# A gated state-space and expert kernel on eight cores: the work in front of the scan reordered, states one pass ahead, the splitting of weights moved to GpSimd

## The chip, the cores and the metric

The kernel runs on the 8 cores of one Trainium2 chip. Every core runs the same program on its own rows and there is no exchange between cores. The metric is device time in microseconds of the slowest core. Three runs of the kernel before gave 85.37 to 85.66 us, median 85.54 us.

## The reference

Inputs are x (4 x 256 x 256), a context (4 x 256 x 128), two gates, and weights. Two blocks follow one another, each added to x with the tanh of its gate:

```
h  = silu(conv4(in_proj(context)))                 # 256 channels, 256 time steps
dt = softplus(dt_w @ (xw[:8] @ h) + dt_b);  B, C = xw[8:] @ h   # 16 states
state = state * exp(dt * A) + (dt * h) * B;  y = sum(state * C) + D * h
x  = x + tanh(g0) * y * silu(layernorm(x)^T)       # the scan block
w  = softmax of the 8 largest of 32 router logits
x  = x + tanh(g1) * sum_e w_e * down_e(silu(gate_e(n)) * up_e(n)),  n = layernorm(x)
```

The experts have 96 units each, all 32 are computed for every row, with the weight zero for those not chosen. Results are wanted at float32 accuracy.

## The kernel before

**Tiling.** A core has one sequence's half: T = 128 time steps of one of four batches, all 256 channels as H = 2 halves of 128 partitions. A core with the second half of a sequence also needs the state that the first half leaves. It computes the history's dt and u as well (columns 0 to 127, its own steps are 128 to 255); on a core with a first half these are multiplied to nothing by a flag (0 or 1).

**Front.** TensorE makes the in-projection (L817), the product of the two dt weights, Wc (L822, operands of 8 rows), the bias of dt (L825, operands of one row) and then dt's argument from u (L832). The four convolution taps are ScalarE's first one and VectorE's others (L598), u is made at L610. Softplus is written out in ScalarE functions (L429, L433, L438), VectorE steps (L620, L626, L633) and one addition on VectorE or GpSimd. The product of dt and u is du (GpSimd, L328). `keep_awake(bank, n)` (L809) issues n matmuls on zeros, 512 columns each, "fillers"; the constants FILL_... set n for each place.

**Scan.** 16 states are done in 8 steps of PAIR = 2. Step 0 runs over all 256 time steps on both halves (`full_drive`, `full_scan`). For steps 1 to 7 the history's effect is computed as a matmul instead: exponents (L899, a product of the sums of dt with diagonals of A), their exponential ET (ScalarE, L475), ET times du (GpSimd, L353 and L361, `leave` and `leave_both`), and a product with B (L909, `states`) that is added to the first column of the drive. VectorE does `drive` (L676), `scan` (L688) and `product` with C (L697), TensorE adds products into Y (L919, `add_products`). The rows of B and C are spread over the partitions by TensorE (L872, `b_rows`, `c_rows`). Decays of a core's own steps are ScalarE's (L481, `own_decay`). Diagonals of A come from GpSimd (L306).

**Norm.** Y is multiplied with silu(z) (L724), x is added, the layer norm gives xn (L734), which TensorE transposes (L975).

**Experts.** The 32 experts are 8 chunks of 4. Gate and up products (L998, L999, L1004) are made of float16 high and low parts: three products each. ScalarE writes the high part of a chunk's gate and up weights (L515, `split_high`) and of its down weights (L526, `split_high_down`); the low parts are differences: GpSimd has gate (L385), the up part of chunks 0 and 1 and all down parts (L391), VectorE has the up part from chunk 2 on (L768). VectorE weights the hidden units (L781), TensorE transposes them (L1013), ScalarE and VectorE split that too (L561, L792), and nine matmuls add it to the output (L1024). The chunks use buffers of the scan (ET, X, diagA, dA) when it is done with them.

**Order.** Each engine's program is one list written out by hand and executed in order; engines meet by semaphores (`wait_ge`, `then_inc`). Weights come by the sync engine's queue in a fixed order, the dt weights by ScalarE's. So an instruction that waits holds all behind it on its engine.

## Time and profile before

| | |
|---|---|
| Runs, median | 85.54 us |
| Profiled execution, span of its slowest core (7) | 83.5 us |
| Spans of the other cores | 80.0 to 83.3 us |
| TensorE busy (matmul / weight load) | 72.8 / 51.4 us |
| GpSimd, VectorE, ScalarE busy | 55.9, 55.0, 51.5 us |
| Chain that ended last | TensorE 50%, GpSimd 22%, VectorE 10%, ScalarE 6% |
| Moved by DMA | 10.62 MB, ended at about 36.5 us |

The profile is of one execution. Its span goes from the first to the last instruction; a run's time holds some 2 us more around it. Busy time of TensorE includes the fillers. The chain of waits goes back from the last instruction, each time to what released it. A line is that of kernel.py, often inside a helper that is called from many places; then the tile names and the times tell which call it is.

### The profile page before, as it was taken

Reading aid. Unit: us, or ns where it says so; the run is one execution under the profiler, and the core shown is the slowest. Engines: PE = TensorE matmul, PEld = TensorE weight load, DVE = VectorE, ACT = ScalarE, POOL = GpSimd, SP = SyncE. Lnnn points to the kernel's source line nnn. Section 1 sums busy time; section 2 is a strip of 40 time slices with the busy share of each in tenths; the row PEclk is TensorE's granted clock in tenths of the full one; section 3 lists DMA queues with packets and bytes.
Section 4 is the critical chain, followed back from the end, with each engine's and each line's share of the span. In section 5 each row is a group of like instructions: output and inputs, shape, how many; then the busy total and the mean of one; then the engine's idle time right before and its main releaser. Section 6 shows DMA issues by size and latency. Waiting matters only on the chain.

```text
span 83.5 us, 1358 instructions; the slowest of 8 cores (80.0 to 83.5 us)
## 1 busy us (share of the span) xinstructions
PE 72.8 (87%) x433; PEld 51.4 (62%) x433; DVE 55.0 (66%) x119; ACT 51.5 (62%) x105; POOL 55.9 (67%) x61
## 2 busy tenths in 40 slices
PE   5799999998899977999497998979996988979970
PEld 2157437793789967998494336547764656566840
DVE  1017950089986898998976736499987866852640
ACT  3244650493999977559992123999893959544500
POOL 2053693045839999756599990008999999999910
PEclk9999999999999999999965579999999999999999
DMA  2899999999999989920000000000000000000001
GB/s 34 160 243 233 280 315 336 318 309 331 350 342 368 326 304 333 348 77 4 0 8 0 0 0 0 0 0 0 0 0 8 0 0 0 0 0 0 0 0 63
DMA packets 2438, 10.62 MB, mean 127 GB/s; under 512 B 376, under 2 KB 888, under 8 KB 2176
## 3 DMA queue, kind: packets, MB, share of 16 engines
q1 hardware_dynamic: 2416, 10.52, 40.0%
q10 hardware_dynamic: 16, 0.02, 0.3%
q8 instruction: 3, 0.05, 0.2%
q14 instruction: 3, 0.02, 0.1%
HBM read 10.41 MB, written 0.13 MB: 126 GB/s over the span
## 4 chain that ended last, share of the span: by engine, by line
PE 50%; POOL 22%; DVE 10%; ACT 6%; issue 5%; DMA 4%; DVEq 0%
PE ps L809 12%; DVE X L688 6%; POOL X L385 6%; POOL ET L385 6%; PE ps L899 5%; POOL dA L391 5%; DMA pk<-first 4%; PE ps L909 4%; POOL diagA L391 4%; PE ps L1024 4%; PE ps L919 3%; PE ps L832 3%; PE ps L817 3%; PE ps L822 2%; DVE X L697 2%
## 5 line engine op out<-in xcount | busy, mean ns | idle before, releaser
L809 PE MATMUL ps<-zeros 128*128 128x512 bf16 x37 | 14.4, 533 | 0.9 <-POOL zeros L295 0.9
L385 POOL TENSOR_TENSOR early<-wgu,early 128x768 f16<-128x768 f32 x6 | 9.7, 1642 | 7.8 <-ACT early L515 7.8
L306 POOL TENSOR_TENSOR diagA<-ident,Aneg 128x256 f32<-128x256 f32 x14 | 8.2, 615 | 3.9 <-DVE Aneg L583 3.9
L781 DVE SCALAR_TENSOR_TENSOR softplus<-ps,we,softplus 128x96 f32<-128x96 f32 x32 | 7.9, 307 | 2.6 <-PE ps L1004 1.5
L688 DVE TENSOR_TENSOR_SCAN X<-dA,ps 128x512 f32<-128x512 f32 x7 | 8.5, 1217 | 1.5 <-PE ps L909 1.4
L361 POOL TENSOR_TENSOR ET<-ET,duT 128x512 f32<-128x512 f32 x6 | 7.6, 1273 | 2.0 <-ACT ET L475 2.0
L809 PEld LDWEIGHTS ps<-zeros 128*128 128x128 bf16 x37 | 4.5, 128 | 7.2 <-issue 5.5
L481 ACT ACTIVATE dA<-dt,Aneg 128x127 f32<-128x127 f32 x28 | 8.9, 389 | 0.0
L909 PEld LDWEIGHTS ps<-Bh,ET 128*128 128x128 f32 x56 | 7.6, 199 | 0.3
L792 DVE TENSOR_TENSOR hT<-ps,hT 128x384 f16<-128x384 f32 x8 | 4.4, 553 | 4.4 <-ACT hT L561 4.4
L391 POOL TENSOR_TENSOR dA<-wd,dA 128x768 f16<-128x768 f32 x4 | 7.3, 1821 | 0.0
L899 PE MATMUL ps<-diagA,tail 128*128 128x256 f32 x28 | 7.3, 382 | 0.0
L909 PE MATMUL ps<-Bh,ET 128*128 128x1 f32 x56 | 7.0, 245 | 0.0
L919 PE MATMUL ps<-ident,X 128*128 128x128 f32 x32 | 5.9, 316 | 1.0 <-DVE X L697 1.0
L555 ACT ACTIVATE softplus<-ps 128x384 f32<-128x384 f32 x8 | 3.9, 491 | 4.6 <-PE ps L1004 4.6
L391 POOL TENSOR_TENSOR diagA<-wd,diagA 128x768 f16<-128x768 f32 x4 | 6.6, 1638 | 0.0
L475 ACT ACTIVATE ET<-ps 128x512 f32<-128x512 f32 x7 | 4.2, 594 | 3.2 <-PE ps L899 3.0
L515 ACT ACTIVATE early<-wgu 128x1536 f16<-128x1536 f32 x4 | 5.9, 1475 | 0.0
L676 DVE TENSOR_TENSOR ps<-du,ps 128x512 f32<-128x512 f32 x7 | 4.8, 692 | 1.1 <-DVE X L688 0.5
L998 PE MATMUL ps<-early,xhi 128*128 128x384 f16 x16 | 5.2, 326 | 0.3 <-ACT xhi L544 0.3
L999 PE MATMUL ps<-early,xhi 128*128 128x384 f16 x16 | 5.2, 326 | 0.0
L919 PEld LDWEIGHTS ps<-ident,X 128*128 128x128 f32 x32 | 4.1, 163 | 1.8 <-DVE X L697 1.8
(155 smaller groups left out, 172.1 us busy)
## 6 DMA issues: line engine op xcount, KB each, us to landing
wgu<-w_gu SPq DMA_DIRECT2D x8, 768.0 KB, 17.6
wd<-w_dn SPq DMA_DIRECT2D x2, 1536.0 KB, 20.0
pk<-first SPq DMA_DIRECT2D x1, 280.0 KB, 3.5
xzs<-xz SPq DMA_DIRECT2D x1, 256.0 KB, 5.1
pk<-later SPq DMA_DIRECT2D x1, 193.0 KB, 4.4
xrs<-xr SPq DMA_DIRECT2D x1, 128.0 KB, 15.1
out<-softplus SPq DMA_DIRECT2D x1, 128.0 KB, 1.7
ident<-eye SPq DMA_DIRECT2D x1, 64.0 KB, 3.3
```

The source lines that it names most:

```text
L306: nc.gpsimd.tensor_tensor(diagA[:, h, i:i + PAIR, :], ident[:, :].unsqueeze(1).to_broadcast([P, PAIR, P]), Aneg[:, h * NS + PAIR * s:h * N ...
L361: nc.gpsimd.tensor_tensor(ET[:, s - 1, :, :, :], ET[:, s - 1, :, :, :], duT[:, :].rearrange("p (h d) -> p h d", h=H).unsqueeze(2).to_broad ...
L385: nc.gpsimd.tensor_tensor(lo.rearrange("p k c -> p (k c)"), wgu[:, c, w, :, :].rearrange("p k c -> p (k c)"), hi.rearrange("p k c -> p (k ...
L391: nc.gpsimd.tensor_tensor(wd_parts(c)[:, 1, :, :], wd[:, c * CM:(c + 1) * CM, :], wd_parts(c)[:, 0, :, :], ALU.subtract).then_inc(low_down, 1)
L481: ins = nc.scalar.activation(dA[:, n - PAIR, h, 1:], dt[:, h, T + 1:], ACT.Exp, scale=Aneg[:, h * NS + n:h * NS + n + 1])
L515: nc.scalar.activation(slot(c)[:, 0, :, :, :].rearrange("p w k c -> p (w k c)"), wgu[:, c, :, :, :].rearrange("p w k c -> p (w k c)"), ACT ...
L688: nc.vector.tensor_tensor_scan(X[:, n, :, :].rearrange("p k h t -> p (k h t)"), dA[:, n, :, :].rearrange("p k h t -> p (k h t)"), drives(s ...
L781: ins = nc.vector.scalar_tensor_tensor(hh[:, c % 2, units], U(c)[:, units], we[:, n:n + 1], sg[:, c % 2, units], ALU.mult, ALU.mult)
L809: ins = mm(ps[:, bank, :], zeros[:, :].to_broadcast([P, P]), zeros[:, :].to_broadcast([P, 512]), start=True, stop=True, skip_group_check=True)
L899: return mm(args(s)[:, h * PAIR * P:(h + 1) * PAIR * P], tail[:, h, :], diagA[:, h, i:i + PAIR, :].rearrange("p k d -> p (k d)"), start=Tr ...
L909: ins = mm(drives(s)[:, j * T:j * T + 1], ET[:, s - 1, h, k, :], Bh[:, n:n + 1], start=False, stop=True, skip_group_check=True)
L919: ins = mm(Y[:, h * P:(h + 1) * P], tile, ident[:, :], is_transpose=True, start=False, stop=True, skip_group_check=True)
```

## The change

- Start: 8 start fillers (6 before), 2 before the product for dt (8), 2 each at five waits of the norm (10 in one block), 3 (1) after the last two states; other counts as below. The dt weights' tile has 128 rows, cleared by VectorE before the DMA is issued.
- Convolution: VectorE does the last three taps of both halves; the statistics of z come after u; GpSimd normalises z later, between state factors.
- The flag: it is multiplied into the history's u once (`uh`), and no longer into B's history and into the decays at the cut. du is made in two pieces.
- Softplus: GpSimd adds the one for both halves; a buffer less.
- Scan: `states(s + 1)` is issued ahead of the products of step s, and exponents are three steps ahead. The high part of chunk 0 and its two low parts stand inside the loop.
- Experts: GpSimd makes all low parts of gate and up; chunks 0 to 3 are split before the experts start. Down products of chunks 0 and 1 (WHOLE = 2) take float32 operands, with no split of these weights. The gate product of a chunk is issued ahead of the transposes of the chunk two before it.

The diff, cut to what the prediction speaks of:

```diff
-FILL_START, FILL_CONV, FILL_U, FILL_SOFTPLUS, FILL_DT, FILL_STEP, FILL_NORM = 6, 8, 0, 4, 2, 1, 10
+FILL_START, FILL_CONV, FILL_U, FILL_SOFTPLUS, FILL_DT, FILL_STEP, FILL_NORM = 8, 2, 1, 2, 3, 3, 2
...
         ident = sb("ident", [P, P])
-        dtw = sb("dtw", [RANK, 3, DI])
+        dtw = sb("dtw", [P, 3, DI])
...
+            def one_plus(h):
+                pool.wait_ge(ev_done, h + 1)
+                nc.gpsimd.tensor_scalar(wv[:, h, :], ev[:, h, 0:L], 1.0, 1.0, ALU.add, ALU.mult).then_inc(wv_done, 1)
...
+                pool.wait_ge(uh_ready, 1)
+                nc.gpsimd.tensor_tensor(du[:, h, 0:T], dt[:, h, 0:T], uh[:, h, :], ALU.mult)
+                nc.gpsimd.tensor_tensor(du[:, h, T:], dt[:, h, T:], u[:, h, T:], ALU.mult).then_inc(du_ready, 1)
...
             pool.wait_ge(ident_in, 16)
...
-            diagonals(1)
...
-            nc.gpsimd.tensor_tensor(ch[:, 1, :], ch[:, 1, :], t1[:, :], ALU.add).then_inc(tap01_done, 1)
...
+            for s in range(1, 5):
+                diagonals(s)
+            pool.wait_ge(first_in, 16)
+            pool.wait_ge(u_ready, H)
+            nc.gpsimd.tensor_scalar(uh[:, :, :], u[:, :, 0:T], c1("flag"), None, ALU.mult).then_inc(uh_ready, 1)
+            diagonals(5)
+            one_plus(0)
+            one_plus(1)
             pool.wait_ge(pow_set, 1)
             pool.wait_ge(z_var, 1)
             nc.gpsimd.tensor_tensor(rs1[:, :], mv1[:, :, 1], minus_half[:, :], ALU.pow).then_inc(z_rstd, 1)
...
-            pool.wait_ge(ev_done, 2)
-            nc.gpsimd.tensor_scalar(wv[:, 1, :], ev[:, 1, 0:L], 1.0, 1.0, ALU.add, ALU.mult).then_inc(wv_second, 1)
             times_u(0)
             times_u(1)
...
-            pool.wait_ge(duT_kept, 1)
-            leave(1)
-            leave_both(2)
-            diagonals(5)
-            leave_both(3)
-            diagonals(6)
-            leave_both(4)
-            diagonals(7)
-            pool.wait_ge(z_sigmoid, 1)
-            pool.wait_ge(zn_ready, H)
-            nc.gpsimd.tensor_tensor(sz[:, :, :], zn[:, :, :], ez[:, :, :], ALU.mult).then_inc(sz_ready, 1)
-            for s in range(5, STEPS):
-                leave_both(s)
...
-            split_low(0, 0, low_gate)
-            split_low(0, 1, low_up_early)
-            split_low(1, 0, low_gate)
-            split_low(1, 1, low_up_early)
-            for c in range(CHUNKS):
+            diagonals(6)
+            pool.wait_ge(duT_kept, 1)
+            leave(1)
+            pool.wait_ge(later_in, 16)
+            nc.gpsimd.tensor_tensor(diagD[:, :, :], ident[:, :].unsqueeze(1).to_broadcast([P, H, P]),
+                                    c2("D").unsqueeze(2).to_broadcast([P, H, P]), ALU.mult).then_inc(diagD_ready, 1)
+            leave_both(2)
+            normal_z(0)
+            normal_z(1)
+            leave_both(3)
+            diagonals(7)
+            leave_both(4)
+            split_low(0, 0)
+            leave_both(5)
+            split_low(0, 1)
+            leave_both(6)
+            leave_both(7)
+            pool.wait_ge(z_sigmoid, 1)
+            pool.wait_ge(zn_ready, H)
+            nc.gpsimd.tensor_tensor(sz[:, :, :], zn[:, :, :], ez[:, :, :], ALU.mult).then_inc(sz_ready, 1)
+            split_low(1, 0)
+            split_low(1, 1)
+            split_low(2, 0)
+            split_low(2, 1)
+            split_low(3, 0)
+            split_low(3, 1)
+            for c in range(WHOLE, CHUNKS):
+                split_low_down(c)
                 if c + 2 < CHUNKS:
-                    split_low(c + 2, 0, low_gate)
-                split_low_down(c)
+                    split_low(c + 2, 0)
+                    split_low(c + 2, 1)
...
-            act.dma_start(dtw[:, :], dt_w).then_inc(dtw_in, 16)
+            act.wait_ge(dtw_clear, 1)
+            act.dma_start(dtw[0:RANK, :, :], dt_w).then_inc(dtw_in, 16)
...
-            nc.scalar.activation(t1[:, :], proj(1)[:, 1:1 + L], ACT.Copy,
-                                 scale=cwh[:, 1, 1:2]).then_inc(tap1_done, 1)
+            def half_tanh(h):
+                act.wait_ge(tap_done, (TAPS - 1) * (h + 1))
+                nc.scalar.activation(th(h), ch[:, h, :], ACT.Tanh).then_inc(th_done, 1)
+            half_tanh(0)
             act.wait_ge(Wc_ready, 1)
             nc.scalar.activation(WcT[:, :, :].rearrange("p k d -> p (k d)"), pWc, ACT.Copy).then_inc(Wc_kept, 1)
-            for h in range(H):
-                act.wait_ge(tap_done, (TAPS - 1, 2 * TAPS - 3)[h])
-                nc.scalar.activation(th(h), ch[:, h, :], ACT.Tanh).then_inc(th_done, 1)
+            half_tanh(1)
...
+            hist_decay(1)
+            own_decay(2)
+            own_decay(3)
+            hist_decay(2)
+            own_decay(4)
+            own_decay(5)
+            hist_decay(3)
+            own_decay(6)
+            own_decay(7)
+            hist_decay(4)
             split_high(0)
+            own_decay(8)
+            own_decay(9)
+            hist_decay(5)
+            act.wait_ge(zn_ready, H)
+            nc.scalar.activation(ez[:, :, :], zn[:, :, :], ACT.Exp, scale=-1.0).then_inc(ez_done, 1)
+            own_decay(10)
+            act.wait_ge(ez_done, 1)
+            nc.scalar.activation(ez[:, :, :], ez[:, :, :], ACT.Ln, bias=1.0).then_inc(ez_log, 1)
+            own_decay(11)
+            hist_decay(6)
+            act.wait_ge(ez_log, 1)
+            nc.scalar.activation(ez[:, :, :], ez[:, :, :], ACT.Exp, scale=-1.0).then_inc(z_sigmoid, 1)
+            own_decay(12)
+            own_decay(13)
+            hist_decay(7)
+            own_decay(14)
+            own_decay(15)
+            split_high(1)
+            split_high(2)
             act.wait_ge(tg_ready, 1)
             act.wait_ge(szT_psum, 1)
             nc.scalar.activation(szT[:, :], pszT, ACT.Identity, scale=tg[:, 0:1]).then_inc(szT_ready, 1)
-            split_high(1)
-            split_high_down(0)
-            split_high(2)
+            split_high(3)
...
             silu(0)
-            split_high_down(1)
+            split_high_down(2)
...
+            for h in range(H):
+                positive(h)
+                less(h)
+                add_log(h)
...
-            split_low(2)
             for c in range(CHUNKS):
                 if c + 1 < CHUNKS:
                     weighted(c + 1)
-                dve.wait_ge(hT_kept, c + 1)
-                nc.vector.tensor_tensor(hT[:, c % 2, 1, :], TP(c), hT[:, c % 2, 0, :], ALU.subtract).then_inc(hT_low, 1)
-                if c + 3 < CHUNKS:
-                    split_low(c + 3)
+                if c >= WHOLE:
+                    dve.wait_ge(hT_kept, c + 1)
+                    nc.vector.tensor_tensor(hT[:, c % 2, 1, :], TP(c), hT[:, c % 2, 0, :],
+                                            ALU.subtract).then_inc(hT_low, 1)
...
+            pe.wait_ge(ones_set, 1)
+            for h in range(H):
+                mm(pv(h), dtw[:, 2, h * P:(h + 1) * P], ones[:, :], start=True, stop=False)
...
             b_rows(0)
+            c_rows(0)
             b_rows(1)
-            for h in range(H):
-                ins = exponents(2, h)
-            ins.then_inc(args_ready, 1)
-            c_rows(0)
+            both_exponents(2)
+            states(1)
...
+            both_exponents(3)
             for s in range(1, STEPS):
-                if s + 2 < STEPS:
-                    for h in range(H):
-                        ins = exponents(s + 2, h)
-                    ins.then_inc(args_ready, 1)
-                states(s)
-                if s in (2, 4):
-                    b_rows(s // 2 + 1)
+                if s + 1 < STEPS:
+                    states(s + 1)
                 if s in (2, 4, 6):
                     c_rows(s // 2)
-                if s == 5:
+                if s in (1, 3):
+                    b_rows((s + 3) // 2)
+                if s + 3 < STEPS:
+                    both_exponents(s + 3)
+                if s == 6:
...
+            keep_awake(4, FILL_NORM)
+            pe.wait_ge(yz_ready, 1)
+            keep_awake(4, FILL_NORM)
+            pe.wait_ge(xp_ready, 1)
+            keep_awake(4, FILL_NORM)
+            pe.wait_ge(x_stats, 1)
+            keep_awake(4, FILL_NORM)
+            pe.wait_ge(x_log, 1)
...
+                if c < WHOLE:
+                    pe.wait_ge(wd_in[c * 2 // CHUNKS], 16)
+                    for i in range(CM):
+                        ins = mm(O, hT_whole(c)[:, i * P:(i + 1) * P], wd[:, c * CM + i, :], start=False, stop=True,
+                                 skip_group_check=True)
+                    ins.then_inc(down_done, 1)
+                    return
...
+                gate(c + 2)
+                if c == 0:
+                    pe.wait_ge(we_ready, 1)
+                    mm(O, zeros[:, :].to_broadcast([P, P]), zeros[:, :].to_broadcast([P, DI]), start=True, stop=True,
+                       skip_group_check=True)
                 hidden(c)
-                gate_up(c + 2)
+                up(c + 2)
```

## Rows read from the trace of the kernel before

**Rows 1.** The table of the cores.
```profile
core 2: 80.0 us, clock 0.954
...
core 7: 83.5 us, clock 0.957
```

**Rows 2.** Chain of waits of core 7: start us, us, what.
```profile
10.09 3.53 PE ps L809 x8
...
13.62 2.42 PE ps L832 x8
...
22.66 0.86 PE ps L899 x4
...
46.02 3.71 PE ps L809 x10
...
80.83 0.48 DVE softplus L798
```

**Rows 3.** Timeline of core 7's start: start us, us, engine, line, operation.
```profile
0.83 0.27 DVE L578 MEMSET ones<- 1x256 f32 x1 [0.83 <-PEq L1090]
...
4.29 2.09 PE L817 MATMUL ps<-pk 128*128 128x259 f32 x4 [0.67 <-DMA pk<-first]
...
8.94 0.99 DVE L598 SCALAR_TENSOR_TENSOR ch<-ps,cwh,ch 128x256 f32<-128x256 f32 x2
...
9.17 0.71 POOL L321 TENSOR_TENSOR rs<-mv,minus_half 128x2 f32<-128x2 f32 x1 [0.96 <-DVE mv L606]
...
9.85 0.96 DVE L610 SCALAR_TENSOR_TENSOR u<-ps,ch 128x256 f32<-128x256 f32 x2
...
15.65 0.38 ACT L429 ACTIVATE softplus<-ps 128x256 f32<-128x256 f32 x1 [3.99 <-PE ps L832]
...
27.35 1.22 DVE L688 TENSOR_TENSOR_SCAN X<-dA,ps 128x512 f32<-128x512 f32 x1 [1.01 <-PE ps L909]
```

**Rows 4.** Timeline of core 2, TensorE.
```profile
6.99 1.92 PE L809 MATMUL ps<-zeros 128*128 128x512 bf16 x8
...
10.42 1.97 PE L832 MATMUL ps<-u,WcT 128*128 128x256 f32 x8 [1.51 <-DVE u L610]
```

**Rows 5.** Groups by line, core 7: xcount, busy us, mean ns, idle before.
```profile
L688 DVE TENSOR_TENSOR_SCAN X<-dA,ps 128x512 f32<-128x512 f32 x7 | 8.5, 1217 | 1.5 <-PE ps L909 1.4
...
L481 ACT ACTIVATE dA<-dt,Aneg 128x127 f32<-128x127 f32 x28 | 8.9, 389 | 0.0
...
L361 POOL TENSOR_TENSOR ET<-ET,duT 128x512 f32<-128x512 f32 x6 | 7.6, 1273 | 2.0 <-ACT ET L475 2.0
...
L391 POOL TENSOR_TENSOR diagA<-wd,diagA 128x768 f16<-128x768 f32 x4 | 6.6, 1638 | 0.0
...
L676 DVE TENSOR_TENSOR ps<-du,ps 128x512 f32<-128x512 f32 x7 | 4.8, 692 | 1.1 <-DVE X L688 0.5
...
L697 DVE TENSOR_TENSOR X<-X,ps 128x512 f32<-128x512 f32 x6 | 4.1, 682 | 0.1
```

**Rows 6.** Busy by stretch: span, each engine's busy us, granted clock, DMA, GB/s.
```profile
42.00:42.50 0.50, 0.50 (x6) 0.50 (x5) 0.48 (x1) 0.50 (x2) 0.50 (x2) 0.70 0.00 0
```

**Rows 7.** Timeline of core 7, norm and experts.
```profile
40.50 8.04 POOL L385 TENSOR_TENSOR early<-wgu,early 128x768 f16<-128x768 f32 x5 [1.20 <-ACT early L515]
...
48.37 0.54 DVE L734 TENSOR_SCALAR xn<-ps,mv,rs 128x256 f32<-128x256 f32 x1 [0.73 <-ACT rs L541]
...
50.30 0.32 PE L998 MATMUL ps<-early,xhi 128*128 128x384 f16 x1 [0.35 <-ACT xhi L544]
...
55.21 0.94 DVE L768 TENSOR_TENSOR early<-wgu,early 128x768 f16<-128x768 f32 x1
...
57.29 1.48 ACT L515 ACTIVATE ET<-wgu 128x1536 f16<-128x1536 f32 x1
...
67.92 1.43 DVE L768 TENSOR_TENSOR X<-wgu,X 128x768 f16<-128x768 f32 x1
...
68.49 2.36 POOL L385 TENSOR_TENSOR X<-wgu,X 128x768 f16<-128x768 f32 x1
```

More of the change, by code:

```diff
@@ L174, in build @@
         pbc = ps[0:PARTS, 3, 0:T]
-        pBh = ps[:, 6, 0:NS]
+        pBh = ps[:, 3, T:T + NS]
         def pv(h):
@@ L900, in exponents, with both_exponents @@
                           diagA[:, h, i:i + PAIR, :].rearrange("p k d -> p (k d)"), start=True, stop=True)
+            def both_exponents(s):
+                for h in range(H):
+                    ins = exponents(s, h)
+                ins.then_inc(args_ready, 1)
             def states(s):
@@ new lines, in gate, with up, product_of @@
+                pe.wait_ge(high_done, c + 1)
+                pe.wait_ge(low_gate, c + 1)
+                product_of(c, 0, G(c), g_ready)
+            def up(c):
+                if c >= 2:
+                    pe.wait_ge(h_done, c - 1)
+                pe.wait_ge(low_up, c + 1)
+                product_of(c, 1, U(c), up_ready)
+            def product_of(c, w, bank, ready):
+                part = slot(c)
+                for k in range(H):
+                    pe.wait_ge((xhi0_ready, xhi1_ready)[k], 1)
+                    mm(bank, xhi[:, k, :], part[:, 0, w, k, :], start=(k == 0), stop=False)
+                    mm(bank, xhi[:, k, :], part[:, 1, w, k, :], start=False, stop=False)
+                if c == 0 and w == 0:
+                    logits()
+                for k in reversed(range(H)):
+                    pe.wait_ge(xlo_ready, 2 - k)
+                    ins = mm(bank, xlo[:, k, :], part[:, 0, w, k, :], start=False, stop=(k == 0))
+                ins.then_inc(ready, 1)
@@ L1026, in down @@
                 ins.then_inc(down_done, 1)
[L1028 to L1033 removed]
+            for c in range(2):
+                gate(c)
+                up(c)
+            for c in range(CHUNKS - 2):
+                gate(c + 2)
[3 more added lines that the diff above has]
+                       skip_group_check=True)
                 hidden(c)
[L1035 removed]
+                up(c + 2)
                 if c == CHUNKS - 3:
```

213 lines of the change are left out of this document (71 added, 142 removed).

## The prediction

> **What bounds the kernel now.** I read the table of the cores first. The slowest core sets the time, and here the cores differ although all run the same program: core 2 spans 80.0 us, core 7 83.5 us [rows 1]. The chain of waits says why. On core 7 it goes through eight filler matmuls (10.09 to 13.62) and only then into the product that makes dt's argument (L832) [rows 2]. But u, which L832 waits for, was complete on VectorE at 9.85 + 0.96 = 10.81 [rows 3]. So some 2.8 us are filler alone. These fillers start 3.53/8 = 0.44 us apart, the rate of 512 columns at 1.2 GHz. On core 2 the same eight take from 6.99 to 8.91, about 0.22 us each, the 2.4 GHz level, TensorE then idles 1.51 us for u, and L832 starts at 10.42 [rows 4]; that core stays ahead by the 3.5 us to its end. What TensorE did before: on core 7 the first fillers leave an idle 0.67 us before the first product at 4.29 [rows 3], and after that come matmuls of 8 rows and of one row.
>
> The middle is the scan. VectorE repeats scan, drive, product: 1.22 + 0.69 + 0.68 us with gaps under 0.05 [rows 5]. From the first scan at 27.35 [rows 3] the chain is mostly VectorE, with a stay at TensorE now and then. At 42.0 to 42.5 the granted clock falls (mean 0.70 [rows 6], so at about 42.2, to the 1.2 GHz level). The last products are added by 46.02, and ten more fillers hold TensorE to 49.73; with 3.71 us for ten they ran at 1.2 GHz nearly to the end [rows 2].
>
> The last stage (the experts) starts at 50.30, call it M, and ends 31.0 us later (80.83 + 0.48, [rows 2, 7]). Its chain is GpSimd splitting weights into high and low halves: two instructions a chunk, 2.36 and 1.64 us. The 2.36 is the form beside VectorE's own split, which is itself 0.94 alone and 1.43 beside GpSimd [rows 5, 7].
>
> **The change, part by part, on core 7.**
>
> *Start.* Eight start fillers instead of six end at 0.88 + 8 x 0.427 = 4.3, on the arrival of the first load (4.29), and the idle 0.67 is gone. The dt weights are padded with zeros to 128 rows, so the next matmuls fill the array's rows. I take it that the clock then rises by 5 us, as core 2 has it, where the idle time was shorter. The four first pieces end at 5.7 instead of 6.38, the eight after at 7.4, two fillers at 7.85. The zeroing is 768 elements a partition; the row at hand is 256 in 0.27 us [rows 3], so 0.8 us, before the DMA of these weights is issued. It is hidden: that DMA is issued at 1.7 instead of 0.72 and is wanted at 5.7. If it lands late, up to 0.5 us comes out of the idle time after the fillers.
>
> *Convolution.* All six taps now run on VectorE, at 0.50 each (0.99 for two [rows 3]), but the statistics of z no longer stand ahead of them. First tap at 6.0, last end at 9.05, u complete at 9.95 instead of 10.81. L832 starts at 9.55, when its first half is there, instead of 13.62. It has one filler (0.2) inside now, so the first absolute value is at 11.35, not 15.65 [rows 3]: 4.3 us earlier. TensorE's idle before it is 1.7 us, about the 1.51 over which core 2 kept its clock [rows 4].
>
> *Softplus to exponents.* GpSimd now adds the one for both halves, raises to the power -0.5 (0.71 us [rows 3]) ahead of the du products, and does each du in two pieces; VectorE loses one operation and the two cuts by the flag; TensorE has two fillers fewer and two more inside. Put in order, dt's second half comes 0.4 sooner after the first absolute value, and fillers eat it again. I take 7.0 us from absolute value to exponents as before (22.66 - 15.65, [rows 2, 3]); ends: 0.5 less, 0.7 more if the power delays du. Exponents at 18.3.
>
> *First state.* Before, the state product of step 1 stood behind the exponents of step 3. Now it follows those of step 2, and GpSimd starts its two multiplications when ET is there: states at 21.7, scan at 21.85, against 27.35. That is 3.55 us after the exponents instead of 4.7, and the lead is now 5.5.
>
> *Scan loop.* States one pass ahead. By VectorE the pass is 2.57 (1.22 + 0.69 + 0.68 less 0.02, the ops overlap). ScalarE needs per pass 0.60 + 1.26 (two decays, 28 in 8.9 us [rows 5]) and GpSimd 1.27 for the state factors [rows 5]; with the z work and the splits of chunk 0 placed between them (1.48, 2 x 1.61) they come 0.2 to 1 us before VectorE asks. The rows of C still follow the states on TensorE, in passes 2, 4 and 6, and cost 0.15, 0.4 and 0.25. Sum: five passes 12.85, the sixth 1.95, the last scan and two half products 2.0, waits 0.8: products end at 39.5, before 45.2. Lead 5.5 to 5.7.
>
> *Fillers at the end of the scan.* Three instead of one after steps 6 and 7. After the last exponents TensorE has little to do, and there the clock fell before, 3.8 us ahead of the sum (42.2 to 46.02); now I expect it at 37.5. At 2.4 GHz the six fillers end before the last product and the sum stands at 40.2. At 1.2 GHz throughout they push it to 42.2. I take 41.3 (one group at each level), against 46.02: lead 4.7.
>
> *Norm.* Ten fillers in one block become five pairs with waits. Before, they held TensorE to 49.73 while the normalised rows were ready at 48.37 + 0.54 = 48.91 [rows 7]. At 2.4 GHz the pairs hide in the chain of the norm and M is 3.55 after the sum; at 1.2 GHz ten of them last 4.27, and M is 4.7 after it; I take 3.9, so M = 45.2 (50.30 before, lead 5.1). Between 43.8 and 46.9 the clock decides.
>
> *Experts.* GpSimd alone splits, three instructions a chunk: 3 x 1.61 (five took 8.04 [rows 7]) = 4.83 instead of 2.36 + 1.6 = 3.93 [rows 7]. That is 0.9 us more for each of the four late chunks. Against it: chunks 0 to 3 are split ahead (two pieces in the loop, six from 37.1 to 46.8), and two of eight down splits are gone. ScalarE makes the high part of chunk 4 after it has copied the first hidden block. Before, it ran from 57.29 for 1.48 [rows 7], that is from M + 7.0; the split of chunk 3 stood ahead of the copy. That one is done early now, so the high part runs from about M + 6.6 to M + 8.1, and GpSimd has waited for it since 49.9 + 1.6, with its first down split done. Then eight gate and up splits and three down splits, 11 x 1.605 = 17.65: the last up split is ready at M + 25.75. Behind it: product 1.0, weighting 1.05, transpose and copy 1.0, low part 0.6, last third of the down product and the sum 1.35: compute ends at M + 30.75, before M + 31.0. The stage gains 0.25, nothing more. The two down products in float32 are 3 matmuls of 256 columns each, 3 x 0.43 (L899 is four pieces in 0.86 [rows 2]) instead of nine f16 pieces of 0.11, 0.3 us more on a TensorE that waits for GpSimd: free.
>
> The Trainium skill says (SBUF — State Buffer, Who interferes with whom) that a VectorE instruction with two SBUF inputs and a GpSimd one that reads SBUF exclude each other for the whole instruction. The trace agrees: a VectorE split issued at 67.92 lasts 1.43 instead of 0.94, and the GpSimd split begun meanwhile 2.36 instead of 1.64. By this rule the up splits off VectorE take 0.7 from each GpSimd split, as the sum has it. The GPSIMD Engine Reference (Engine selection) advises against such a move, as two-input work is about twice as slow there; 1.64 to 0.94 agrees, and it speaks against this part of the change.
>
> **Sum.** M is 5.1 earlier and the stage 0.25 shorter: span 83.5 - 5.35 = 78.15. Such an order misses a few waits of 0.05 to 0.2, I add 0.4: 78.6. The median of the runs is 85.54, 2.04 above this execution's span; that stays around it. Forecast 80.6 us.
>
> **Rivals.** (A) The clock doesn't rise at the start, or is lost in the idle time before L832. For: on core 7 it did not rise there before. Against: it did on core 2, behind a shorter idle time. Then the first absolute value is at 14.2 instead of 11.35: +2.8, 83.4. (B) The scan's end runs at 1.2 GHz throughout and the fillers push (M 46.9): +1.7, 82.3. (C) The opposite, the clock holds: M 43.8, 79.2. (D) Slower: GpSimd, now alone on the chain, runs its splits in the long form, 2.36 instead of 1.605, because another VectorE operation of the stage gets in its way. 11 x 0.755 = +8.3: 88.9. It decides from 0.45 us per split. Against: the down splits beside VectorE's weighting take 1.64 [rows 5]. (E) The late chunks' GpSimd time takes back the whole lead, because chunk 4 starts some 5 us later than I have it: no change; the rows show no such wait.
>
> **How the numbers follow.** Forecast 0.55 (79.4 to 81.8), A 0.14, B 0.12, C 0.12, D 0.04, E 0.03. Beyond 0.3% (what this measurement tells from no change) faster: 0.94, same 0.02, slower 0.04. The range that leaves out two in ten is 78.8 to 82.9; A's and D's times lie mostly outside.
>
> **What would show it.** In the changed kernel: fillers of the start and the two before L832 at 0.22 us on every core, cores within 1 us of each other (else A); first scan near 21.9; scans 2.57 apart with TensorE or GpSimd waits under 0.5; the granted clock and the last product's sum (41.3); GpSimd splits at 1.6, its wait before chunk 4 about 1.7 us, and compute's end 30.75 after M. It is wrong if the first scan comes after 24, or if a split lasts over 2 us.

## The result and the profile after

The changed kernel takes 80.6 us (median of five runs, 80.42 to 80.75) against 85.64 us before (85.37 to 85.76, five runs beside them): a ratio of 0.944, 95% interval 0.936 to 0.952. The forecast was 80.6. But the sum holds one reason that is only half right and two parts that cancel, and the experiments are about those. The ratios leave out executions in which the four cores of one half of the chip were over 1% longer than the other four at a lower clock, or whose time was over 1.5% above that kernel's fastest; of the kernel without padding below only one in six is left (82.07 us), so it has no ratio.

The profiled execution's slowest core is core 3, 78.8 us; the others span 77.2 to 78.7 (before 80.0 to 83.5, [rows 1]).

TensorE's timeline at the start (start, duration, engine, line, operation, and in brackets the idle time before it and what ended it):

```profile
4.29 2.01 PE L817 MATMUL ps<-pk 128*128 128x259 f32 x4
6.14 1.03 PE L821 MATMUL ps<-dtw 128*128 128x256 f32 x4
7.00 1.03 PE L825 MATMUL ps<-ones,dtw 128*128 128x256 f32 x4
7.87 0.60 PE L809 MATMUL ps<-zeros 128*128 128x512 bf16 x2
9.73 1.10 PE L832 MATMUL ps<-u,WcT 128*128 128x256 f32 x4 [1.27 <-DVE u L624]
```

From one line to the next, four pieces of L817 take 1.85 us and four of L821 only 0.86: the rate doubles at about 6 us, to the 2.4 GHz level (on the other cores between 4 and 7 us). The profile's granted clock reads 1.00 before and behind this step, so at the start the rate has to be read from the durations. L832 follows u at 9.73, where on core 7 before it stood behind eight fillers at the lower rate [rows 2].

VectorE in the scan, up to the sum's first use (L734):

```profile
22.36 1.22 DVE L698 TENSOR_TENSOR_SCAN X<-dA,ps 128x512 f32<-128x512 f32 x1 [0.94 <-PE ps L915]
24.92 1.21 DVE L698 TENSOR_TENSOR_SCAN X<-dA,ps 128x512 f32<-128x512 f32 x1
...
27.63 0.69 DVE L707 TENSOR_TENSOR X<-X,ps 128x512 f32<-128x512 f32 x1 [0.67 <-PE ps L871]
28.24 1.21 DVE L698 TENSOR_TENSOR_SCAN X<-dA,ps 128x512 f32<-128x512 f32 x1
30.00 0.70 DVE L686 TENSOR_TENSOR ps<-du,ps 128x512 f32<-128x512 f32 x1 [0.55 <-PE ps L871]
...
38.22 1.21 DVE L698 TENSOR_TENSOR_SCAN X<-dA,ps 128x512 f32<-128x512 f32 x1
39.54 0.75 DVE L707 TENSOR_TENSOR X<-X,ps 128x256 f32<-128x256 f32 x2
41.72 0.43 DVE L734 TENSOR_TENSOR ps<-ps,szT 128x256 f32<-128x256 f32 x1 [1.43 <-PE ps L925]
```

Scans are 2.56 apart but for two passes that wait for the rows of B and C (L871), and the last one, which comes 1.92 after the one before. The last product is made at 40.29, the sum is ready at 41.69. The same time on TensorE by windows (window, length, busy time and count of the matmuls, weight loads, VectorE, ScalarE, GpSimd, then granted clock, DMA share, GB/s), of core 3:

```profile
36.00:37.00 1.00, 1.00 (x11) 1.00 (x12) 1.00 (x2) 1.00 (x2) 0.49 (x2) 0.90 0.08 31
37.00:38.00 1.00, 1.00 (x8) 1.00 (x7) 0.90 (x2) 1.00 (x1) 1.00 (x1) 0.50 0.06 16
40.00:41.00 1.00, 1.00 (x7) 0.75 (x7) 0.29 (x1) 0.01 (x1) 1.00 (x2) 0.89 0.00 0
```

and of core 2:

```profile
37.00:38.00 1.00, 1.00 (x8) 0.52 (x6) 1.00 (x2) 1.00 (x3) 1.00 (x2) 1.00 0.10 35
```

On four cores (0, 1, 3, 4) the granted clock falls, at 36.8 on core 3 and at 37.3 to 37.5 on the others, and is back 3.4 us later; on the other four it holds. So VectorE reads the sum at 41.55 to 41.72 on the four and at 40.13 to 40.45 on the rest. That is the whole difference between their spans (78.6 to 78.8, and 77.2 to 77.5). In the other four executions the mean clock of two to four cores is lower in the same way, and they are not the same cores each time.

GpSimd, scan and experts:

```profile
23.36 1.58 POOL L375 TENSOR_SCALAR zn<-xzs,mv,rs 128x128 f32<-128x128 f32 x2
24.91 1.27 POOL L366 TENSOR_TENSOR ET<-ET,duT 128x512 f32<-128x512 f32 x1
...
50.09 1.64 POOL L389 TENSOR_TENSOR diagA<-wd,diagA 128x768 f16<-128x768 f32 x1 [3.46 <-ACT diagA L525]
53.62 3.25 POOL L382 TENSOR_TENSOR ET<-wgu,ET 128x768 f16<-128x768 f32 x2 [1.89 <-ACT ET L514]
56.83 1.65 POOL L389 TENSOR_TENSOR dA<-wd,dA 128x768 f16<-128x768 f32 x1
...
68.05 3.23 POOL L382 TENSOR_TENSOR X<-wgu,X 128x768 f16<-128x768 f32 x2
```

No split lasts over 1.65 us, where the one beside VectorE's took 2.36 before [rows 7]. From 53.62 on there is no gap until the last up split is ready at 71.28. TensorE behind it:

```profile
71.38 0.32 PE L1014 MATMUL ps<-X,xhi 128*128 128x384 f16 x1
...
72.68 1.15 PE L1049 MATMUL ps<-dA,hT 128*128 128x256 f16 x9
73.66 0.49 PE L1031 MATMUL ps<-ident,softplus 128*128 128x128 f32 x3
73.99 1.15 PE L1049 MATMUL ps<-diagA,hT 128*128 128x256 f16 x9
74.97 1.15 PE L1049 MATMUL ps<-dA,hT 128*128 128x256 f16 x9
```

The experts start (M) at 45.42 and compute ends at 76.64.

### The profile page after: what moved, and what is told of

It is laid out like the page before. It is cut to its first block, busy times and chain, and to the rows that moved or that the text cites. A ratio compares the mean times of both kernels' runs of the same rounds, so it can differ in the third digit from the quotient of the medians.

```text
span 78.8 us, 1334 instructions; the slowest of 8 cores (77.2 to 78.8 us)
## 1 busy us (share of the span) xinstructions
PE 69.5 (88%) x428; PEld 49.6 (63%) x428; DVE 46.1 (58%) x108; ACT 49.4 (63%) x102; POOL 61.1 (78%) x70
## 3 DMA queue, kind: packets, MB, share of 16 engines
q1 hardware_dynamic: 2416, 10.52, 41.7%
## 4 chain that ended last, share of the span: by engine, by line
PE 43%; POOL 34%; DVE 7%; issue 7%; ACT 5%; POOLq 0%; ACTq 0%; DVEq 0%
PE ps L809 10%; POOL ET L382 8%; POOL ET L366 8%; POOL X L382 6%; POOL dA L389 4%; PE ps L1049 4%; DVE ch L619 4%; PE ps L1014 3%; PE ps L925 3%; PE ps L1020 3%; PE ps L1015 3%; PE ps L915 3%; PE ps L832 2%; PE ps L851 2%; POOL diagA L389 2%
## 5 line engine op out<-in xcount | busy, mean ns | idle before, releaser
L809 PE MATMUL ps<-zeros 128*128 128x512 bf16 x38 | 12.7, 453 | 1.0 <-POOL zeros L300 0.9
L382 POOL TENSOR_TENSOR early<-wgu,early 128x768 f16<-128x768 f32 x8 | 12.9, 1643 | 0.5 <-ACT early L514 0.5
L794 DVE TENSOR_TENSOR hT<-ps,hT 128x384 f16<-128x384 f32 x6 | 3.3, 556 | 11.2 <-ACT hT L586 11.2
L586 ACT ACTIVATE hT<-ps 128x384 f16<-128x384 f32 (+1 forms) x8 | 3.9, 491 | 8.7 <-PE ps L1031 8.7
L915 PEld LDWEIGHTS ps<-Bh,ET 128*128 128x128 f32 x56 | 6.9, 191 | 2.2 <-issue 1.8
L382 POOL TENSOR_TENSOR ET<-wgu,ET 128x768 f16<-128x768 f32 x4 | 6.5, 1649 | 1.9 <-ACT ET L514 1.9
L389 POOL TENSOR_TENSOR diagA<-wd,diagA 128x768 f16<-128x768 f32 x3 | 4.9, 1641 | 3.5 <-ACT diagA L525 3.5
L809 PEld LDWEIGHTS ps<-zeros 128*128 128x128 bf16 x38 | 3.8, 111 | 5.7 <-issue 1.9
L382 POOL TENSOR_TENSOR X<-wgu,X 128x768 f16<-128x768 f32 x4 | 6.5, 1633 | 0.0
L1014 PE MATMUL ps<-early,xhi 128*128 128x384 f16 x16 | 5.2, 326 | 0.3 <-ACT xhi L570 0.3
```

What stands on the lines that cost most here:

```text
L382: nc.gpsimd.tensor_tensor(lo.rearrange("p k c -> p (k c)"), wgu[:, c, w, :, :].rearrange("p k c -> p (k c)"), hi.rearrange("p k c -> p (k ...
L389: nc.gpsimd.tensor_tensor(wd_parts(c)[:, 1, :, :], wd[:, c * CM:(c + 1) * CM, :], wd_parts(c)[:, 0, :, :], ALU.subtract).then_inc(low_down, 1)
L809: ins = mm(ps[:, bank, :], zeros[:, :].to_broadcast([P, P]), zeros[:, :].to_broadcast([P, 512]), start=True, stop=True, skip_group_check=True)
L915: ins = mm(drives(s)[:, j * T:j * T + 1], ET[:, s - 1, h, k, :], Bh[:, n:n + 1], start=False, stop=True, skip_group_check=True)
L1014: mm(bank, xhi[:, k, :], part[:, 0, w, k, :], start=(k == 0), stop=False)
```

## The experiments

Each ran against the kernel before on the same chip, but they ran on four chips, on which the kernel before took 85.26 to 85.37 us. So a difference of 0.3 us between two changed kernels is not told from none. Where times by core are given they are those of the profiled execution.

### The start: what brings the clock and what holds it

**The kernel before with two fillers instead of eight ahead of L832.** `FILL_CONV = 8` becomes 2.

> The kernel before with 2 fillers instead of 8 ahead of L832, nothing else. Theory (the clock at the start is what the fillers bought, and what the change gets otherwise): L832 starts at about 11.0 instead of 13.6, but runs at the 1.2 GHz level (3.4 us for its eight pieces instead of 2.0 to 2.6), and what follows it too, so most of the 2.6 us is given back: 84.5, between 83.5 and 86. Rival (the six fillers were simply in the way): all of it stays, 82.8.

85.88 us, ratio 1.008 (1.000 to 1.016). L832 does start at 9 to 11 us instead of 10.4 to 13.5, but on seven of eight cores wholly or in part at the lower rate:

```profile
7.76 1.03 PE L809 MATMUL ps<-zeros 128*128 128x512 bf16 x2
9.18 3.75 PE L832 MATMUL ps<-u,WcT 128*128 128x256 f32 x8 [0.39 <-DVE u L610]
```

Eight pieces take 3.75 us on core 3; the chain before has them in 2.42 [rows 2]. The first absolute value comes at 12.1 to 13.6 on these cores, and lower-rate work behind it takes the rest back. On five of the seven the rate had risen and was lost, on two (0 and 4) it had not risen before L832. So the eight fillers, which look like waste in the chain, did work for TensorE's clock.

**The kernel before with the new start**: 8 start fillers, 2 ahead of L832, dt weights and ones padded to 128 rows.

```
-FILL_START, FILL_CONV, ... = 6, 8, ...
+FILL_START, FILL_CONV, ... = 8, 2, ...
...
-dtw = sb("dtw", [RANK, 3, DI])
+dtw = sb("dtw", [P, 3, DI])      # zeros beyond RANK
...
-ones = sb("ones", [1, L])
+ones = sb("ones", [P, L])
...
```

> The kernel before with the new start alone: 8 start fillers, dt weights padded to 128 rows, 2 fillers ahead of L832. Theory: the granted rate is 2.4 GHz on every core before L832, which starts at VectorE's u (10.4), as on core 2 of before: 82.2 (minus 3.4). Rival (the clock is lost again in the idle time ahead of L832, 2 us here): like the run with 2 fillers alone, 84.5.

84.08 us (82.42 to 85.06), ratio 0.974 (0.964 to 0.984): faster, but by 2% or not is unclear, and the median is nearer to the rival's 84.5 than to the 82.2 expected. In the traced execution, the fastest of four (82.42), L832 runs at the higher rate on every core (on core 3: eight pieces in 1.96 us, at 8.94). In the others two or three cores span 81.1 to 83.2 us at a mean clock of 0.916 to 0.937, where the traced one has 78.9 to 80.6, and no trace shows at which place they lose it. The rest of the 5 us needs the other edits; L832 starts at 8.6 to 10.8 us here and at 9.1 to 9.7 in the change, where the taps and the statistics of z free u earlier.

**The changed kernel without the padding.**

```
-dtw = sb("dtw", [P, 3, DI])
+dtw = sb("dtw", [RANK, 3, DI])
...
-mm(pv(h), dtw[:, 2, ...], ones[:, :], ...)
+mm(pv(h), dtw[0:1, 2, ...], ones[0:1, :], ...)
```

> The changed kernel with the dt weights' tile back at 8 rows, and one row for the bias: no zeroing, no padding. Theory (closing the idle time before the first product makes the clock rise; core 2 of before had unpadded weights and rose): no change, 80.6 within 0.3. Rival (the rows of the following matmuls decide): the start is at 1.2 GHz on some or all cores, 82 to 83.4.

83.59 us (81.13 to 83.87), above the change in every one of six executions. On core 0:

```profile
4.27 1.75 PE L815 MATMUL ps<-pk 128*128 128x259 f32 x4
5.95 1.13 PE L819 MATMUL ps<-dtw 8*128 8x256 f32 x4
6.92 1.02 PE L823 MATMUL ps<-ones,dtw 1*128 1x256 f32 x4
7.88 0.61 PE L807 MATMUL ps<-zeros 128*128 128x512 bf16 x2
9.55 2.04 PE L830 MATMUL ps<-u,WcT 128*128 128x256 f32 x4 [1.06 <-DVE u L622]
```

The rate has doubled by 6 us, with matmuls of 8 and of 1 row behind it, and it is lost again ahead of L830 (four pieces in 2.04 us instead of 1.10; the granted clock of 9 to 10 us is 0.56). So it goes on cores 0, 1, 2, 6 and 7; cores 3, 4 and 5 keep it over an idle time as long (1.31 us on core 3). Their first absolute value is at 10.6 to 11.2, the others' at 12.4 to 13.2. With the padding no core lost it in any trace, over 1.61 us of idle time on cores 2 and 5 of the change, and over 2.44 on core 7 of the kernel before with the new start. What the padding does is hold the clock across the wait for u. How many microseconds that is worth in all is less well shown. The traced execution is the fastest of the six, and its slowest core is only 0.5 us above the change's (79.3 against 78.8), as at the scan's end the granted clock holds on all eight of its cores and the sum is read at 42.3 at the latest, against 41.7; in the five slower ones the longest core takes 80.3 to 82.1 us at a mean clock of 0.937 to 0.957, and no trace shows where.

**The changed kernel with six start fillers**, padding kept.

> The changed kernel with 6 start fillers instead of 8, padding kept: the idle 0.7 us before the first product is back. Theory: the clock rises later, during the dt matmuls or the convolution's fillers or only after them; first absolute value 1 to 2.8 us later on the cores concerned, time 81.5 to 83.4. Rival (padding alone is enough, the matmuls after it count as the fillers do): 80.6 to 81.0.

80.76 us (80.37 to 81.25), ratio 0.948 (0.942 to 0.954): no different from the change. But the idle time goes with a late rise on most cores. On core 5 the first product comes 0.57 us after the fillers' end:

```profile
4.19 2.09 PE L817 MATMUL ps<-pk 128*128 128x259 f32 x4 [0.57 <-DMA pk<-first]
6.08 1.91 PE L821 MATMUL ps<-dtw 128*128 128x256 f32 x4
7.78 1.85 PE L825 MATMUL ps<-ones,dtw 128*128 128x256 f32 x4
9.47 0.60 PE L809 MATMUL ps<-zeros 128*128 128x512 bf16 x2
9.91 1.02 PE L832 MATMUL ps<-u,WcT 128*128 128x256 f32 x4
```

There the rate doubles only at 9.4 us, as on cores 2 and 6 (0.69 and 0.49 us idle), while on core 3 (0.31 us idle) L821 is fast already at 5.69. It is no rule: core 1, with 0.51 us idle, is fast from 4.13, and so are cores 3 and 7 of the kernel before with two fillers, from 4.54 and 4.26, with 0.92 and 0.64 us idle. The late rise costs little: u's first half is there at about 9.6 and L832 starts at 9.91, and the latest first absolute value of any core is at 11.73, where it is 11.52 in the change. With eight fillers every traced core has the higher rate by 7 us; the padding is what pays.

### States one pass ahead

**The changed kernel with the states made in their own pass**, as before: `states(s)` at the head of pass s instead of `states(s + 1)`, and no `states(1)` ahead of the loop.

> The changed kernel with each state product issued in its own pass, behind the exponents of step 3 for step 1, instead of one pass ahead. Theory: the first scan comes 1.2 to 2.1 us later than the 22.4 of the changed kernel, and the passes stay near 2.6: 82 to 83. Rival (the state was covered, VectorE is the bound anyway): first scan at 22.4, 80.6.

84.99 us, ratio 0.992 (0.988 to 0.997), where 82 to 83 was expected. The first scan comes at 24.0 to 24.7 instead of 21.7 to 22.4. And the last one waits, here on core 3:

```profile
38.03 1.22 DVE L698 TENSOR_TENSOR_SCAN X<-dA,ps 128x512 f32<-128x512 f32 x1
39.35 0.69 DVE L707 TENSOR_TENSOR X<-X,ps 128x512 f32<-128x512 f32 x1
42.15 1.22 DVE L698 TENSOR_TENSOR_SCAN X<-dA,ps 128x512 f32<-128x512 f32 x1 [2.12 <-PE ps L915]
```

The states of step 7 now stand on TensorE behind the rows of C, silu(z)'s transposes, the products of step 6 and three fillers, all of which wait for VectorE's product; at the lower clock they end at 42.05. So on core 3 the first scan is 2.0 us later than in the change, the last one 3.9, and the sum is read 3.5 later (45.17 against 41.72). The order alone is not all of it: on cores 0 and 7, whose clock holds, the last scan waits only 0.73, and on five cores the clock, once fallen, is still at the lower level at 45 us, where in the change it is back after 3.4. One order of TensorE's list is worth 4.4 us in the time, with what it brings on of the clock. It also shows what three fillers cost when something waits behind them.

### The end of the scan

**The changed kernel with one filler instead of three after the last two states** (`FILL_STEP = 1`).

> The changed kernel with 1 filler instead of 3 after steps 6 and 7. Theory: on cores where the clock fell, four fillers less at 0.43 us bring the sum of the products up to 1.3 us forward, but the clock falls on more cores and stays low for longer, into the norm's fillers: 80.6, between 79.8 and 81.5. Rival (fillers are pure loss): 79.5. Rival (fillers hold the clock): 82.

79.90 us, ratio 0.937 (0.932 to 0.942): 0.7 us faster; all four times (79.62 to 80.02) are below the change's five, though the intervals of the ratios overlap. The clock falls on two cores here, 1 and 3 (core 3: 0.97 at 36 to 37, 0.50 at 37 to 40), but less work lies behind the fall: the sum is read at 40.2 to 41.1 on all cores. It does not fall on more cores with one filler than with three. So three fillers do not hold the clock there, they lengthen what it slows down.

**The changed kernel with the rows of C ahead of the states, and chunk 0's low parts behind the scan loop.**

```
-    states(s + 1)
-    if s in (2, 4, 6): c_rows(s // 2)
+    if s in (2, 4, 6): c_rows(s // 2)
+    states(s + 1)
...
```

> The changed kernel with the rows of C issued ahead of the next step's states, and the two GpSimd splits of chunk 0 moved from inside the scan loop to behind it. Theory (the passes of 3.3 and 3.0 us are product waiting for C's rows, which wait behind states, which wait for GpSimd): all passes 2.57, products end 1.1 us earlier, GpSimd's idle 3.5 us before chunk 4's work takes the moved splits: 79.5. Rival (the end of the scan hangs on the fillers and the clock): 80.6.

80.33 us (80.30 to 80.35), ratio 0.943 (0.939 to 0.948). The last scan starts 0.9 us earlier, and the cores with a held clock read the sum at 39.3 to 40.0, 0.8 us earlier. Cores 3 and 6, whose clock fell at 37.0 and 37.1, read it at 41.3 to 41.4 all the same, and they set the time. A gain ahead of a fall of the clock is worth what the slowest core makes of it, here 0.3 us, which the intervals do not tell from nothing.

### The experts

**The changed kernel with the up weights' low parts of chunks 4 to 7 on VectorE.**

```
-                    split_low(c + 2, 0);  split_low(c + 2, 1)     # GpSimd
+                    split_low(c + 2, 0)                           # GpSimd
+                if 4 <= c + 3 < CHUNKS: split_low(c + 3)          # VectorE, behind hT's low part
```

> The changed kernel with VectorE making the up low parts of chunks 4 to 7 again, GpSimd the rest. Theory (the late chunks hang on GpSimd's total, 4.85 us a chunk alone against 3.95 when shared): the stage's end comes 2.5 to 3.5 us earlier, 77.8. Rival (the two engines exclude each other, so sharing wins nothing, and the change was right to give all to GpSimd): 80.6 or later.

77.71 us (77.70 to 77.77), ratio 0.913 (0.908 to 0.917): 2.9 us faster than the change, as expected (77.8). The experts' stage of core 3 by windows, first the change's, then this kernel's:

```profile
45.42:76.64 31.22, 28.23 (x191) 19.77 (x191) 13.64 (x52) 18.87 (x30) 23.71 (x15) 1.00 0.00 1
```

```profile
44.24:72.74 28.50, 27.67 (x191) 19.96 (x191) 18.94 (x56) 18.87 (x30) 21.14 (x12) 1.00 0.00 1
```

The stage is 2.7 us shorter, on core 7, the slowest of this run, as well (28.5). TensorE's 28 us of work is the bound now; in the change 3 us of waiting lie beside it. The two engines still hold each other up: VectorE's four splits took 0.96, 2.22, 1.03 and 1.69 us, four GpSimd splits 2.36 to 2.42. It pays nevertheless, since a moved split takes 1.64 off GpSimd and an overlap puts 0.72 back.

**The changed kernel with no down product in float32** (`WHOLE = 0`; the high parts of chunks 0 and 1 on ScalarE behind chunk 3's, the low parts on GpSimd behind the early splits).

> The changed kernel with no down product in float32: the down weights of chunks 0 and 1 are split like the others, their high parts on ScalarE behind the one of chunk 3's gate and up weights, their low parts on GpSimd behind the six early splits of chunks 1 to 3. Theory: GpSimd had 3.46 us without work before the down split of chunk 2 (46.6 to 50.09), and two more of 1.64 us fill just that time; ScalarE has 3.39 us idle before the norm for two parts of 0.83; TensorE gets nine pieces of 0.11 instead of six of 0.22 for each of the two chunks, 0.6 us less in all, but waits for GpSimd later. So the time stays: 80.4 to 80.9, and the float32 products of the change brought nothing. Rival, the term as the prediction counted it (two down splits less on the engine that sets the end): 80.6 + 3.3 = 83.9.

80.57 us (80.49 to 80.60), ratio 0.943 (0.940 to 0.947): the same as the change. GpSimd of core 0:

```profile
41.60 4.83 POOL L382 TENSOR_TENSOR early<-wgu,early 128x768 f16<-128x768 f32 x3
46.39 1.65 POOL L389 TENSOR_TENSOR diagA<-wd,diagA 128x768 f16<-128x768 f32 x1
47.99 1.64 POOL L389 TENSOR_TENSOR dA<-wd,dA 128x768 f16<-128x768 f32 x1
49.92 1.65 POOL L389 TENSOR_TENSOR diagA<-wd,diagA 128x768 f16<-128x768 f32 x1 [0.29 <-ACT diagA L527]
53.45 3.25 POOL L382 TENSOR_TENSOR ET<-wgu,ET 128x768 f16<-128x768 f32 x2 [1.88 <-ACT ET L516]
```

The two added splits fill the 3.46 us in which GpSimd waited in the change, and the late chunks start when they did. In this order the float32 products bought nothing.

**The three helpful edits together** (VectorE's up parts, one filler, rows of C first and chunk 0's low parts behind the loop), and **the same with no down product in float32**. The second adds the edit of the run above.

> The changed kernel with the three edits that helped alone: up weights of chunks 4 to 7 split on VectorE, one filler instead of three after the last two steps, the rows of C ahead of the states and chunk 0's splits behind the scan loop. Theory: the stage of the experts is 2.9 us shorter as in the first of them; in front of it the last scan starts 0.9 us earlier and without fillers nothing lies behind it at the lower clock, so the sum comes near 39.6 to 40 on all cores instead of 41.6 on the slowest, 1.6 us. 80.6 - 2.9 - 1.6 = 76.1, from 75.8 to 76.5. Rival: what the scan gives back is eaten in the experts, as chunk 4's place and TensorE's early chunks wait for the splits of chunks 0 to 3, which now lie behind the scan: 77 or more.

76.63 us (76.61 to 76.78), ratio 0.898 (0.895 to 0.901), the fastest of all here, 4.0 us below the change, and 0.1 above the range expected. M is 43.0 to 44.2; three cores (2, 6, 7) still lose the clock and read the sum at 40.3 to 40.5, where 39.6 to 40 was expected on all.

> The same three edits, and no down product in float32 either (as in the first kernel of this call). Theory: with VectorE's share the experts are bound by TensorE (27.67 of 28.8 us busy), so its 0.6 us less count: 0.3 to 0.6 us below the kernel with two float32 products, 75.6. Rival: GpSimd's two added splits of 1.64 us stand ahead of the low part of chunk 2's down weights and of chunk 4, and delay the down product of chunks 2 and on: 0.5 to 1.5 us above it, since with an earlier norm and later early splits GpSimd has no idle 3.3 us any more.

86.02 us (85.53 to 86.33), ratio 1.009 (1.004 to 1.013): 9.4 us slower than its neighbour, which neither theory had. Three cores span 75.1 to 75.9 us, five 82.9 to 83.7, and in all eleven executions five to eight cores are that long. The three are some 1 us above the kernel with float32 products (73.6 to 75.0), as the rival has it. VectorE of core 7 at the place:

```profile
53.44 9.99 DVE L782 TENSOR_TENSOR ET<-wgu,ET 128x768 f16<-128x768 f32 x1
64.72 0.94 DVE L782 TENSOR_TENSOR ET<-wgu,ET 128x768 f16<-128x768 f32 x1
```

and GpSimd of the same core:

```profile
35.36 12.86 POOL L383 TENSOR_TENSOR early<-wgu,early 128x768 f16<-128x768 f32 x8
48.16 1.66 POOL L390 TENSOR_TENSOR diagA<-wd,diagA 128x768 f16<-128x768 f32 x1
...
52.98 1.66 POOL L383 TENSOR_TENSOR ET<-wgu,ET 128x768 f16<-128x768 f32 x1
...
60.96 1.66 POOL L390 TENSOR_TENSOR dA<-wd,dA 128x768 f16<-128x768 f32 x1
71.99 1.65 POOL L383 TENSOR_TENSOR X<-wgu,X 128x768 f16<-128x768 f32 x1 [9.38 <-ACT X L516]
```

One VectorE split lasts 9.99 us instead of 0.94. It is issued 0.46 us into a GpSimd split and ends 0.8 us after GpSimd stops at 62.6, for want of input; GpSimd had then worked for 27 us without a gap (from 35.36, 18 us before the VectorE split was issued), and all of its splits in that time have their short length (1.66). On core 1, where GpSimd has no gap either and the same VectorE split was issued 0.46 us into the same GpSimd split, it lasted 2.00 and the next GpSimd split 2.37. On core 7 TensorE meanwhile stood for 7.2 us and came back at the lower clock.

**The same kernel with a wait on GpSimd**, behind each late chunk's gate split, until VectorE's up split of that chunk is written.

```
                     split_low(c + 2, 0)
+                    pool.wait_ge(low_up_dve, c - 1)
```

> The kernel before this one, which took 86.02 us, with one wait added: behind its low part of each late chunk's gate weights GpSimd waits until VectorE's low part of the same chunk's up weights is written. There, on five of eight cores, one VectorE split (0.94 us alone) issued 0.46 us into a GpSimd split lasted 9.8 to 10.0 us, and ended 0.8 us after GpSimd had run six more instructions without a gap and stopped for want of input; on the other three cores it lasted 1.75 to 2.0 and the span was 75.1 to 75.9. Theory: GpSimd, with 24 us of work in a row and no wait in it, kept VectorE out; a gap on GpSimd right there lets it in. No VectorE split over 2.5 us, GpSimd 0.9 us idle per late chunk instead of lengthened by 0.72, all cores at 75 to 76.5, time 77.3 (76.8 to 78). Rival: something else held that VectorE instruction (its operands in the memory that TensorE and ScalarE use, a late load), and the ten microseconds stay: 86.

78.55 us (78.38 to 78.78), ratio 0.924 (0.918 to 0.931), all cores at 75.8 to 76.7. No VectorE split lasts over 2.21 us, and GpSimd waits where it should:

```profile
53.11 1.64 POOL L383 TENSOR_TENSOR ET<-wgu,ET 128x768 f16<-128x768 f32 x1
55.64 1.65 POOL L390 TENSOR_TENSOR dA<-wd,dA 128x768 f16<-128x768 f32 x1 [0.89 <-DVE ET L783]
```

So GpSimd's run without a gap is shown to be needed for the stall: with a wait in it the ten microseconds are gone on all cores. It is not the whole cause, since three cores of the run before had the same run and no stall. The time is above what I expected (77.3). A round of GpSimd's three splits takes 4.14 us here (53.11 to 57.25 on core 0) and 3.92 on core 1 of the run before (52.72 to 56.64), since a wait of 0.89 stands where a split was lengthened by 0.72. Four rounds are 0.85, about what the spans have above the undisturbed 75.1 to 75.9.

## Why the prediction was right, and where it wasn't

**Start: number right, reason half right.** First absolute value 11.52, forecast 11.35; L832 at 9.73 against 9.55, over 1.27 us of idle time against 1.7. The zeroing took 0.70 us (0.8) and was hidden; on cores 6 and 7 TensorE waited 0.94 and 0.32 us for the dt weights' DMA behind it, ahead of a wait for u in any case. The step that failed is the role of the closed idle time. Without it every core has the doubled rate by 7 us, and with six fillers and 0.49 us or more of idle time three cores of four had it only at 9.3 to 9.6, but by itself that is worth no more than 0.2 us here. The padding, to which the prediction gave the rise as well, has another work, to hold the clock until u is there, and without it five of eight cores lose some 1.5 us by the first absolute value. Rival A, "or is lost in the idle time before L832", is what the unpadded kernel does.

**Softplus.** 6.82 us, forecast 7.0.

**First state: 0.5 us too short.** The scan comes 4.02 us after the exponents (18.34 to 22.36), not 3.55. GpSimd started on ET at 20.15 as meant, its two multiplications took 1.42, and the eight state matmuls ended at 22.22. The lead of states ahead is the right mechanism; taking it away cost more than its 2.0 us at the first scan, as the last one then waited as well.

**Scan loop.** Waits of 0.67 and 0.55 us, forecast 0.8 in all. One term was mis-sized: the prediction put z's normalising on GpSimd under "0.2 to 1 us before VectorE asks", and it takes 1.58 us for two. It holds the state factors of step 3 from 24.40 to 24.91, the rows of C come behind these states, and VectorE's product waits 0.67. The last product ended at 40.29, forecast 39.5.

**Clock and fillers at the end.** Forecast: falls at 37.5, one group of fillers at each level, sum at 41.3; measured on core 3: falls at 36.8, back at 40.2, sum at 41.69. What the prediction missed is that it falls on only four of eight cores. Rival C (it holds) happened on the other four, which read the sum at 40.1 to 40.5 as that case had it (40.2): rival C and the forecast were true at once, on different cores, where only the slowest counts. That is also why 0.9 us gained ahead of the fall gave next to nothing.

**Norm.** M is 3.70 after the sum is read, forecast 3.9; M itself 45.42 against 45.2.

**Experts: the size right, the account incomplete.** High part of chunk 4 at M + 6.6 (6.6), GpSimd's wait before it 1.89 (1.7), splits of 1.61 to 1.64 (1.605), last up split at M + 25.86 (25.75). The tail was mis-sized by 0.4: 5.36 instead of 5.0. From the split to the weighting it took 1.27 (71.28 to 72.55, forecast 1.0), from the weighting to the low part 1.17 (73.54 to 74.71, forecast 1.0); the rest is within 0.06 of the forecast. What the sum left out are the hand-overs between engines, not other work: the transposes of chunk 6 and nine down matmuls on TensorE run while VectorE weights. Compute ends at M + 31.22; the forecast said 30.75, a gain of 0.25 where there is a loss of 0.2. And "nothing more" hid two large parts of opposite sign. GpSimd alone costs 2.7 us of this stage against a VectorE share for the late chunks. The early splitting of chunks 0 to 3 and the new order must give about as much back (2.5), as the stage was 31.0 us before with VectorE's share and is 28.5 with it now; that is a difference of two stages, no run takes these two parts out by themselves. The prediction named the price (0.9 us a chunk, four chunks: 3.6) and then let it be balanced by the rest. Its other counterweight, two down splits less, is worth nothing in the change.

**Rival D** (GpSimd's splits in the long form) didn't happen in the change, as no other VectorE instruction of the stage has two inputs in SBUF. The Trainium skill says that of two instructions that contend for the shared pair of ports the one issued first has it to its end, and the other blocks (SBUF — State Buffer, Who interferes with whom). By that a blocked instruction waits for one of the other engine's; core 1 agrees (2.00 us, and then GpSimd 2.37), core 7 doesn't (9.99 us, the rest of one GpSimd instruction and five whole ones), and there the measurement decides.

**The sum.** Span 78.8 against 78.6. M was 0.2 late and the experts 0.5 longer; the margin of 0.4 took most of it, and the rest came back in what the runs have around the span (1.8 us instead of 2.04). A right total came from terms each off by up to 0.5 us.

## What to carry to other kernels

A filler that looks like waste in the chain may be what keeps TensorE's clock, and whether it is shows in the duration of the matmuls behind it, core by core; rows of zeros in the operands did that work for less. When work moves to a slower engine and work is taken out ahead of it in the same change, cost each against the stage's other engines by itself: here a move that lost 2.7 us was hidden in a stage that came out even. Where VectorE and GpSimd both read two tiles from SBUF, give GpSimd a wait for VectorE's instruction, or keep such work off one of them, and look at every core: an average or one good core shows nothing of a stall of ten microseconds.

## What the runs showed of the hardware that I had not expected

- A two-input VectorE instruction of 0.94 us lasted 9.8 to 10.0 us on five of eight cores, until GpSimd stopped, and 1.75 to 2.0 on the other three. GpSimd ran without a gap on all of them, and on cores 1 and 7 the same 0.46 us lay between the two issues. What decides between the two is open.
- On one program and at one place the granted clock fell on some cores and not on others (four of eight in the change, two with the rows of C first, three in the fastest kernel, none in the trace without padding), for 3.4 us in the change where core 7 had 6.8 before (42.2 to 49.0).
- Matmuls of 8 rows and of 1 row ran at the higher rate once it was there, but an idle time of 0.83 to 1.06 us behind them lost it on five cores and one of 1.31 did not on three; behind the same matmuls padded to 128 rows it was kept on all cores traced, over up to 2.44 us.
